# Order of the matmuls in blocks of 32 chunks: token halves one after the other instead of in turn

## The chip, the cores and the metric

One Trainium2 chip, all eight of its cores. Each core works on 2048 of the 16,384 tokens with all the weights; two cores share one of the four sequences. The metric is the device time of the slowest core in microseconds.

## The reference

The layer takes x of shape (4, 4096, 1024), normalises it to xn, and adds two branches to it.

```python
xn = _layernorm(x)                       # over 1024 features
# branch 1 ("attention"): running sums over the sequence, a context of 4096 features, two linear layers
magnitude = sigmoid(xn @ W_mag.T + b_mag) * 5.0
mem_r, mem_i = cumsum(magnitude * xn * cos_phi), cumsum(magnitude * xn * sin_phi)
...
context = concat([xn * cos_phi, xn * sin_phi, retrieved_r, retrieved_i])      # 4096 features
h = gelu((layernorm(context) * ln_g + ln_b) @ W1.T + b1)                      # 4096 -> 2048
out1 = xn + h @ W2.T + b2                                                     # 2048 -> 1024
# branch 2 (feed forward), every layer with a scale for each output
h = silu(xn @ w1.T * s1) * (xn @ w2.T * s2)                                   # 1024 -> 4096
h = gelu(h @ h1.T * s)                                                        # 4096 -> 4096
h = gelu(h @ h2.T * s)                                                        # 4096 -> 4096
out2 = h @ w3.T * s3                                                          # 4096 -> 1024
y = x + out1 + out2
```

## The kernel before, in words

**Tiling.** Features lie on the 128 partitions, tokens on the free axis. A core's 2048 tokens are done in two passes (`ps`) of 1024 tokens (`M`), and a matmul takes 128 input features (a chunk, `k`) by 128 output features, with 512 tokens (`C`) moving; so each weight tile is used for two halves `h` of the pass, h = 0 and h = 1. Activations of 4096 features by 1024 tokens fill one of two buffers, `hA` (read through `cA(k, h)`) or `hB` (`cB(k, h)`).

**Stages of a pass, in TensorE's order.** F (L567 to L593): the first layer's two weights, 64 pairs of groups of eight matmuls; each group of eight goes to one PSUM bank (L585). H1 and H2 (L596 to L626): 64 blocks, t = 0 to 63; a block makes 128 output features out of 32 chunks, 64 matmuls (L613). H1 reads `hA` and writes `hB`, H2 the reverse. W3 (L629 to L645): 8 blocks of 32 chunks, the output layer of branch 2. W1 (L648 to L670): 16 blocks of 32 chunks that read the normalised context in `hB` (L661). W2 (L672 to L686): 8 blocks of 16 chunks (L683).

**A block of 32 chunks before the change.** For each chunk both halves in turn: chunk 0 with h = 0 into bank `2p`, chunk 0 with h = 1 into bank `2p + 1`, chunk 1 with h = 0, and so on; `p` is the parity of the block, so four banks serve two blocks. Each matmul has its own weight load. The block's weights are two halves of 16 chunks of 512 KB each; `w_landed` (L493) waits for a half.

**Between blocks.** Before its first matmul a block waits until the block two before it has been read out of its banks, both halves (L599, L632, L634, L651, L653). After a block of H1 or H2 TensorE may do side work for branch 1: a group of eight matmuls for the magnitude or the query (`side_group`, L507), sums for the layer norms (L515, L517, L548, L552).

**Events.** TensorE counts on the semaphore `mm`; `mm_at[st, ps, m, e]` (L206 to L217) is the count at event e of block m. Before, e = 0 comes with chunk 15, h = 1 (matmul 32 of 64), e = 1 with chunk 31, h = 0 (matmul 63), e = 2 with chunk 31, h = 1 (matmul 64).

**Who waits for them.** ScalarE's gelu reads a bank of H1 and H2 (L843) or of W1 (L877) for each half, and between the blocks does the side work (tanh, sines, logarithms, squares). VectorE reads the banks of W3 (L1236) and of W2 (L1251); between two blocks of W3 it normalises four chunks of the context (`normalise`, L1136: L1139, L1141 and L1143), and chunks 28 to 31 after the last block of W3 (L1238). Block 0 of W1 waits for `v_nrm` chunk by chunk (L659); block 0 of H1, of H2 (t = 32) and of W3 likewise wait chunk by chunk for what the stage before made (L609, L611, L641).

**Weights' queue.** POOL issues all weights in order through four slots of 512 KB in `wst` (`slot_in` L441, `half_in` L449, the DMA on L451): the load for half i waits for the event that frees the slot of half i - 4. The side weights go the same queue into `wsd` (L455 to L461).

**SP's queue.** In W3: for block 0 and 1 the residual is loaded; after H2's last event (L390) eight loads of 1 MB bring the context back to `hB` (L392); then for each block the result is stored (L397) and the residual for the block two later is loaded into the same buffer (`load_r`, L373).

Of the kernel before, what the change touches and what calls it, by code (L numbers as in the profile page):

```python
# [116 lines left out]
def build_program():  # L117
# [139 lines left out]
    def cA(m, h):  # L257
        return hA[:, m * M + h * C:m * M + (h + 1) * C]
# [45 lines left out]
    def gel_at(ps, t):  # L304

        return ps * 160 + 2 * t
# [129 lines left out]
    @block.gpsimd  # L436
    def _(gpsimd):
        free_at = []
        sides = [0]

        def slot_in(after):  # L441

            i = len(free_at)
            if i >= 4:
                gpsimd.wait_ge(mm, free_at[i - 4])
            free_at.append(after)
            return i % 4

        def half_in(wd, IN, m, half, after):  # L449
            s = slot_in(after)  # L450
            gpsimd.dma_start(out=wst[:, s * 2048:(s + 1) * 2048],  # L451
                             in_=ap3(wd, m * 128 * IN + half * 2048, [[IN, 128], [1, 2048]])
                             ).then_inc(ld_w[s], 16)

        def side_in(nm, b):  # L455
            n = sides[0]
            sides[0] += 1
            if n >= 2:
                gpsimd.wait_ge(mm_side, n - 1)
            gpsimd.dma_start(out=wsd[:, (n % 2) * 1024:(n % 2 + 1) * 1024],  # L460
                             in_=ap3(dr[nm], b * 128 * D, [[D, 128], [1, D]])).then_inc(ld_ws[n % 2], 16)  # L461

        for ps in range(2):
            for m in range(32):
                s = slot_in(mm_at["F", ps, m, 1, 1])
                for w, nm in enumerate(("fw1_t", "fw2_t")):
                    gpsimd.dma_start(out=wst[:, s * 2048 + w * 1024:s * 2048 + (w + 1) * 1024],
                                     in_=ap3(dr[nm], m * 128 * D, [[D, 128], [1, D]])).then_inc(ld_w[s], 16)
                if ps == 0 and prev_of(m) is not None:
                    side_in("wmag_t", prev_of(m) % 8)  # L470
            for h in range(64):
                st, nm = (("H1", "h1_t"), ("H2", "h2_t"))[h // 32]
                for half in range(2):
                    half_in(dr[nm], DH, h % 32, half, mm_at[st, ps, h % 32, 2 * half])
                if ps == 0 and prev_of(32 + h) is not None:
                    side_in("wmag_t", prev_of(32 + h) % 8)
                d = own_d(ps, h)
                if 0 <= d < 32:
                    side_in("wq_t" if d % 2 else "wmag_t", d // 2 % 8)
            for st, nm, count in (("W3", "w3_t", 8), ("W1", "w1_t", 16)):  # L480
                for m in range(count):
                    for half in range(2):
                        half_in(dr[nm], DH, m, half, mm_at[st, ps, m, 2 * half])
            for m in range(8):
                half_in(dr["w2_t"], DA, m, 0, mm_at["W2", ps, m, 1])

    @block.tensor
    def _(tensor):
# [72 lines left out]
        for ps in range(2):  # L561
# [34 lines left out]
            for t in range(64):  # L596
                m, p = t % 32, t % 2
                if t >= 2:
                    tensor.wait_ge(a_gel, gel_at(ps, t - 1))  # L599
                else:  # L600
                    tensor.wait_ge(a_silu, ps * 64 + 63 + t)
                    tensor.wait_ge(v_h0, ps * 64 + 62 + 2 * t)
                for half in range(2):
                    o = w_landed(1)
                    for kk in range(16):
                        k = half * 16 + kk
                        for h in range(2):
                            if t == 0 and k >= 4:
                                tensor.wait_ge(v_h0, ps * 64 + 2 * k + h + 1)  # L609
                            elif t == 32:  # L610
                                tensor.wait_ge(a_gel, gel_at(ps, k) + h + 1)  # L611
                            src = cA(k, h) if t < 32 else cB(k, h)
                            ins = tensor.matmul(psum[2 * p + h][:, :], wst[:, o + kk * 128:o + kk * 128 + 128],  # L613
                                                src, start=(k == 0), stop=(k == 31))
                            if k == 31 or (k == 15 and h == 1):
                                ins.then_inc(mm, 1)
                if ps == 0:
                    if prev_of(32 + t) is not None:
                        prev_sig(prev_of(32 + t))
                    if cast_of(31 + t):  # L620
                        ln1_sums(*cast_of(31 + t))
                d = own_d(ps, t)
                if 0 <= d < 32:
                    own_side(ps, d)
                if 4 <= d <= 34 and d % 2 == 0:
                    ln2_sums(16 * ps + d // 2 - 2)  # L626


            for m in range(8):  # L629
                p = m % 2  # L630
                if m < 2:
                    tensor.wait_ge(a_gel, gel_at(ps, 63 + m))  # L632
                else:
                    tensor.wait_ge(v_w3, ps * 16 + 2 * m - 2)  # L634
                for half in range(2):
                    o = w_landed(1)
                    for kk in range(16):
                        k = half * 16 + kk
                        for h in range(2):
                            if m == 0:  # L640
                                tensor.wait_ge(a_gel, gel_at(ps, 32 + k) + h + 1)  # L641
                            ins = tensor.matmul(psum[2 * p + h][:, :], wst[:, o + kk * 128:o + kk * 128 + 128],  # L642
                                                cA(k, h), start=(k == 0), stop=(k == 31))
                            if k == 31 or (k == 15 and h == 1):
                                ins.then_inc(mm, 1)  # L645


            for m in range(16):  # L648
                p = m % 2
                if m < 2:  # L650
                    tensor.wait_ge(v_w3, ps * 16 + 14 + 2 * m)  # L651
                else:
                    tensor.wait_ge(a_gel, gel_at(ps, 64 + m - 1))  # L653
                for half in range(2):
                    o = w_landed(1)
                    for kk in range(16):
                        k = half * 16 + kk
                        if m == 0:
                            tensor.wait_ge(v_nrm, ps * 32 + k + 1)  # L659
                        for h in range(2):  # L660
                            ins = tensor.matmul(psum[2 * p + h][:, :], wst[:, o + kk * 128:o + kk * 128 + 128],  # L661
                                                cB(k, h), start=(k == 0), stop=(k == 31))
                            if k == 31 or (k == 15 and h == 1):
                                ins.then_inc(mm, 1)
                if ps == 0:
                    if 2 <= m < 4 or 9 <= m < 11:
                        n = 6 if m < 4 else 7
                        for b in range(4):
                            ln1_sums(n, (m - (2 if n == 6 else 9)) * 4 + b)
# [19 lines left out]
    def _(scalar):  # L689
# [114 lines left out]
        for ps in range(2):  # L804
# [20 lines left out]
            for t in range(64):  # L825
# [13 lines left out]
                elif ps and t == 20:  # L839
                    scalar.wait_ge(v_h0, 128)  # L840
                for h in range(2):
                    scalar.wait_ge(mm, mm_at[st, ps, m, 1 + h])
                    scalar.activation(out=cB(m, h) if t < 32 else cA(m, h), in_=psum[2 * p + h][:, :], func=AF.Gelu,  # L843
                                      scale=col("h1s" if t < 32 else "h2s", m)).then_inc(a_gel, 1)
                if ps == 0:
# [26 lines left out]
            for m in range(16):  # L872
                need(SET_G)
                p = m % 2
                for h in range(2):
                    scalar.wait_ge(mm, mm_at["W1", ps, m, 1 + h])
                    scalar.activation(out=cA(16 + m, h), in_=psum[2 * p + h][:, :], func=AF.Gelu,  # L877
                                      bias=col("b1", m), scale=1.0).then_inc(a_gel, 1)
                if ps == 0:
# [12 lines left out]
    def _(vector):  # L892
# [278 lines left out]
        for ps in range(2):  # L1171
# [57 lines left out]
            for m in range(8):  # L1229
                if m:  # L1230
                    for c in range(4 * m - 4, 4 * m):
                        normalise(ps, c)
                vector.wait_ge(ld_r[m % 2], 16 * (ps * 8 + m // 2 + 1))
                for h in range(2):
                    vector.wait_ge(mm, mm_at["W3", ps, m, 1 + h])
                    vector.scalar_tensor_tensor(out=rhalf(m, h), in0=psum[2 * (m % 2) + h][:, :], scalar=col("s3", m),  # L1236
                                                in1=rhalf(m, h), op0=ALU.mult, op1=ALU.add).then_inc(v_w3, 1)
            for c in range(28, 32):  # L1238
# [79 lines left out]
```

## Time and profile before

| | us |
|---|---|
| median of 3 runs | 3338.15 |
| lowest, highest | 3332.42, 3966.76 |
| the profiled execution, its own time | 3337.45 |
| its span on the slowest core (core 2) | 3335.8 |
| spans of the other cores | 3304.3 to 3327.7 |

The span runs from the first to the last instruction of a core. "Busy" of TensorE counts matmuls that overlap as one stretch, and a matmul's shown duration (379 ns) is longer than its distance from the next one, since they are pipelined: the rate is to be read from starts, not from durations. The weight loads (PEld) run beside the matmuls. Some matmul records are missing from the trace, weight loads hardly any. A row of the windows gives: start and end of the stretch, its length, then busy us and (instructions) of TensorE's matmuls, its weight loads, VectorE, ScalarE and POOL, then the granted clock, the DMA engines' share and GB/s. "PEclk" is the granted clock of TensorE as a share of its full 2.4 GHz.

### The profile page before, as it was taken

How to read it: one execution, taken by the hardware profiler on the slowest of the kernel's cores; microseconds unless marked ns; L12 is line 12 of the kernel's file. 1: busy time of each engine (PE TensorE's matmuls, PEld its weight loads, DVE VectorE, ACT ScalarE, POOL GpSimd, SP SyncE). 2: the span in 40 equal slices, each digit the busy share in tenths (PEclk: the TensorE clock that was granted, in tenths of full speed). 3: DMA queues.
4: the chain of work that ended last, by engine and by line, in shares of the span. 5: the costliest groups of instructions: out<-in, count | busy, mean ns of one | idle time of the engine just before them, and what ended most of it. 6: DMA issues, size and time to landing. Idle time of an engine off the chain costs nothing.

```text
span 3335.8 us, 39849 instructions; the slowest of 8 cores (3304.3 to 3335.8 us)
## 1 busy us (share of the span) xinstructions
PE 3236.7 (97%) x14646; PEld 1463.6 (44%) x14944; DVE 1038.2 (31%) x1904; ACT 863.5 (26%) x1267; POOL 315.1 (9%) x596
## 2 busy tenths in 40 slices
PE   5999999999999999999989999999999999989999
PEld 2444444444444444444434444444444444434444
DVE  4556424334354420532212213435341000035001
ACT  3233444434344331002201113434342000000000
POOL 1111111001000000000001110101000000000000
PEclk9999999999999999999999999999999999999999
DMA  5876655556665655877674456666665444487446
GB/s 110 138 143 133 112 104 102 85 95 97 96 104 93 101 86 106 209 146 135 130 155 76 76 83 98 96 99 100 98 96 89 77 76 77 77 199 145 76 76 139
DMA packets 142030, 361.37 MB, mean 108 GB/s; under 512 B 13712, under 2 KB 30224, under 8 KB 141840
## 3 DMA queue, kind: packets, MB, share of 16 engines
q0 software_dynamic: 85248, 251.70, 47.8%
q1 hardware_dynamic: 56592, 107.10, 13.3%
q8 instruction: 124, 2.03, 0.3%
q14 instruction: 66, 0.54, 0.1%
HBM read 568.46 MB, written 41.94 MB: 183 GB/s over the span
## 4 chain that ended last, share of the span: by engine, by line
PE 88%; DMA 7%; SPq 2%; issue 1%; DVE 1%; ACT 0%; DVEq 0%; ACTq 0%
PE ps L613 53%; PE ps L661 13%; PE ps L585 12%; PE ps L507 5%; PE ps L642 3%; DMA y_fm<-alt 3%; DMA resd<-alt 2%; SPq L392 2%; DMA hB<-xp_fm 1%; PE ps L548 1%; DMA alt<-resd 1%; PE ps L552 1%; DMA hB<-x_fm 1%; PE ps L683 0%; PE ps L515 0%
## 5 line engine op out<-in xcount | busy, mean ns | idle before, releaser
L613 PE MATMUL ps<-hA,wst 128*128 128x512 bf16 x4013 | 889.5, 379 | 4.3
L613 PE MATMUL ps<-hB,wst 128*128 128x512 bf16 x4013 | 884.8, 379 | 4.3
L613 PEld LDWEIGHTS ps<-hB,wst 128*128 128x128 bf16 x4096 | 400.4, 98 | 483.7
L613 PEld LDWEIGHTS ps<-hA,wst 128*128 128x128 bf16 x4096 | 400.4, 98 | 483.7
L585 PE MATMUL ps<-xnt,wst 128*128 128x512 bf16 x2005 | 453.9, 384 | 24.2 <-ACT hB L810 9.4
L661 PE MATMUL ps<-hB,wst 128*128 128x512 bf16 x2008 | 440.9, 379 | 5.4 <-ACT hA L877 3.3
L585 PEld LDWEIGHTS ps<-xnt,wst 128*128 128x128 bf16 x2048 | 201.6, 99 | 271.5 <-issue 36.9
L661 PEld LDWEIGHTS ps<-hB,wst 128*128 128x128 bf16 x2048 | 199.9, 98 | 245.6 <-issue 4.7
L451 POOL DMA_DIRECT2D wst<-h_t x256 | 136.8, 534 | 1689.9 <-PE ps L613 1602.4
L843 ACT ACTIVATE hA<-ps,vec 128x512 bf16<-128x512 f32 x128 | 80.9, 683 | 694.9 <-PE ps L613 682.4
L642 PE MATMUL ps<-hA,wst 128*128 128x512 bf16 x1003 | 225.3, 385 | 18.9 <-DVE alt L1236 17.6
L843 ACT ACTIVATE hB<-ps,vec 128x512 bf16<-128x512 f32 x128 | 80.9, 683 | 579.5 <-PE ps L613 566.7
L696 ACT ACT_TABLE_LOAD x163 | 209.1, 1283 | 7.0 <-DVE hbm L904 4.2
L1236 DVE SCALAR_TENSOR_TENSOR alt<-ps,vec,alt 128x512 f32<-128x512 f32 x32 | 22.5, 746 | 513.7 <-PE ps L642 461.8
L1176 DVE SCALAR_TENSOR_TENSOR hA<-ps,vec,hB 128x512 bf16<-128x512 f32 x128 | 96.0, 750 | 273.8 <-PE ps L585 227.2
L810 ACT ACTIVATE hB<-ps,vec 128x512 f32<-128x512 f32 x128 | 86.9, 684 | 342.6 <-PE ps L585 334.0
L877 ACT ACTIVATE hA<-ps,vec 128x512 bf16<-128x512 f32 x64 | 40.1, 682 | 515.6 <-PE ps L661 515.6
L642 PEld LDWEIGHTS ps<-hA,wst 128*128 128x128 bf16 x1024 | 101.1, 99 | 142.7 <-issue 25.1
L1062 DVE SCALAR_TENSOR_TENSOR tP<-ps,vec,tY 128x512 f32<-128x512 f32 x32 | 24.0, 751 | 432.5 <-PE ps L507 420.0
L451 POOL DMA_DIRECT2D wst<-w_t x112 | 59.1, 528 | 748.2 <-PE ps L661 405.9
L1251 DVE TENSOR_TENSOR alt<-ps,alt 128x512 f32<-128x512 f32 x32 | 20.6, 686 | 339.9 <-PE ps L683 257.4
L507 PE MATMUL ps<-xnt,wsd 128*128 128x512 bf16 x499 | 119.8, 379 | 0.7
(150 smaller groups left out, 1915.4 us busy)
## 6 DMA issues: line engine op xcount, KB each, us to landing
wst<-h_t POOLq DMA_DIRECT2D x256, 512.0 KB, 5.2
wst<-w_t POOLq DMA_DIRECT2D x112, 512.0 KB, 7.0
wst<-fw_t POOLq DMA_DIRECT2D x128, 256.0 KB, 4.9
hB<-xp_fm SPq DMA_DIRECT2D x64, 256.0 KB, 6.2
wsd<-wmag_t POOLq DMA_DIRECT2D x64, 256.0 KB, 6.5
ctxd<-alt SPq DMA_DIRECT2D x32, 512.0 KB, 6.8
alt<-resd SPq DMA_DIRECT2D x32, 512.0 KB, 5.7
hB<-ctxd SPq DMA_DIRECT2D x16, 1024.0 KB, 27.1
```

Source lines behind the costliest of these rows:

```text
L392: sync.dma_start(out=ap3(hB, g * 4 * M, [[32 * M, 128], [M, 4], [1, M]]), in_=ap3(dr["ctxd"], g * 4 * 128 * T + ps * M, [[T, 128], [128 * ...
L451: gpsimd.dma_start(out=wst[:, s * 2048:(s + 1) * 2048], in_=ap3(wd, m * 128 * IN + half * 2048, [[IN, 128], [1, 2048]])).then_inc(ld_w[s], 16)
L507: ins = tensor.matmul(psum[bank][:, :], wsd[:, o:o + 128], mov(k), start=(k == 0), stop=(k == 7))
L585: ins = tensor.matmul(psum[bank][:, :], wst[:, o:o + 128], xn(k, h), start=(k == 0), stop=(k == 7))
L613: ins = tensor.matmul(psum[2 * p + h][:, :], wst[:, o + kk * 128:o + kk * 128 + 128], src, start=(k == 0), stop=(k == 31))
L642: ins = tensor.matmul(psum[2 * p + h][:, :], wst[:, o + kk * 128:o + kk * 128 + 128], cA(k, h), start=(k == 0), stop=(k == 31))
L661: ins = tensor.matmul(psum[2 * p + h][:, :], wst[:, o + kk * 128:o + kk * 128 + 128], cB(k, h), start=(k == 0), stop=(k == 31))
L696: scalar.preload_act_table_set(name)
L810: scalar.activation(out=silu_slot(i), in_=psum[FBANK[2 * i % 5]][:, :], func=AF.Silu, scale=col("s1", m)).then_inc(a_silu, 1)
L843: scalar.activation(out=cB(m, h) if t < 32 else cA(m, h), in_=psum[2 * p + h][:, :], func=AF.Gelu, scale=col("h1s" if t < 32 else "h2s", m ...
L877: scalar.activation(out=cA(16 + m, h), in_=psum[2 * p + h][:, :], func=AF.Gelu, bias=col("b1", m), scale=1.0).then_inc(a_gel, 1)
L1176: vector.scalar_tensor_tensor(out=cA(m, h), in0=psum[FBANK[(2 * i + 1) % 5]][:, :], scalar=col("s2", m), in1=silu_slot(i), op0=ALU.mult, o ...
```

## The change

The loops over h and over the chunks change places in the blocks of H1, H2, W3 and W1: all 32 chunks with h = 0 into bank `2p`, then all 32 with h = 1 into bank `2p + 1`. Both halves of the weights have to stay until the second round has read them. The events come now at: e = 0 with chunk 31, h = 0 (matmul 32), e = 1 with chunk 15, h = 1 (matmul 48), e = 2 with chunk 31, h = 1 (matmul 64). The slots of the weights' halves are freed by events 1 and 2 (before 0 and 2), and the readers of the banks wait for events 0 and 2 (before 1 and 2). W2 and F stay as they are.

```diff
@@ POOL: weights of H1 and H2 (W3 and W1 alike)
-                    half_in(dr[nm], DH, h % 32, half, mm_at[st, ps, h % 32, 2 * half])
+                    half_in(dr[nm], DH, h % 32, half, mm_at[st, ps, h % 32, 1 + half])
@@ TensorE: H1 and H2 (W3 alike, with its own waits)
-                for half in range(2):
-                    o = w_landed(1)
-                    for kk in range(16):
-                        k = half * 16 + kk
-                        for h in range(2):
-                            if t == 0 and k >= 4:
-                                tensor.wait_ge(v_h0, ps * 64 + 2 * k + h + 1)
-                            elif t == 32:
-                                tensor.wait_ge(a_gel, gel_at(ps, k) + h + 1)
-                            src = cA(k, h) if t < 32 else cB(k, h)
-                            ins = tensor.matmul(psum[2 * p + h][:, :], wst[:, o + kk * 128:o + kk * 128 + 128],
-                                                src, start=(k == 0), stop=(k == 31))
-                            if k == 31 or (k == 15 and h == 1):
-                                ins.then_inc(mm, 1)
+                o = [0, 0]
+                for h in range(2):
+                    for k in range(32):
+                        if h == 0 and k % 16 == 0:
+                            o[k // 16] = w_landed(1)
+                        if t == 0 and k >= 4:
+                            tensor.wait_ge(v_h0, ps * 64 + 2 * k + h + 1)
+                        elif t == 32:
+                            tensor.wait_ge(a_gel, gel_at(ps, k) + h + 1)
+                        src = cA(k, h) if t < 32 else cB(k, h)
+                        w = o[k // 16] + k % 16 * 128
+                        ins = tensor.matmul(psum[2 * p + h][:, :], wst[:, w:w + 128], src,
+                                            start=(k == 0), stop=(k == 31))
+                        if k == 31 or (k == 15 and h == 1):
+                            ins.then_inc(mm, 1)
@@ TensorE: W1, its wait for the normalised context
-                        if m == 0:
+                        if m == 0 and h == 0:
                             tensor.wait_ge(v_nrm, ps * 32 + k + 1)
@@ ScalarE: H1 and H2 (W1 alike, and VectorE for W3)
-                    scalar.wait_ge(mm, mm_at[st, ps, m, 1 + h])
+                    scalar.wait_ge(mm, mm_at[st, ps, m, 2 * h])
```

## Rows read from the trace of the kernel before

**Rows 1.** The page's head and its busy times, slowest core.

```profile
span 3335.8 us, 39849 instructions; the slowest of 8 cores (3304.3 to 3335.8 us)
...
PE 3236.7 (97%) x14646; PEld 1463.6 (44%) x14944; DVE 1038.2 (31%) x1904; ACT 863.5 (26%) x1267; POOL 315.1 (9%) x596
```

**Rows 2.** Chain that ended last: start, us, what; F and H2 of pass two.

```profile
1752.30 10.74 PE ps L585 x49
...
1763.09 10.74 PE ps L585 x49
...
2572.46 10.74 PE ps L613 x49
...
2583.25 10.74 PE ps L613 x49
```

**Rows 3.** Windows, core 2: W3; F, H2 and W3 of pass two.

```profile
1322.20:1443.20 121.00, 112.77 (x502) 50.61 (x512) 61.23 (x98) 1.26 (x2) 8.44 (x16) 0.96 0.85 195
...
1743.10:1964.00 220.90, 219.83 (x997) 99.81 (x1018) 47.65 (x64) 43.28 (x63) 31.12 (x59) 0.99 0.48 80
...
2447.00:2929.00 482.00, 479.65 (x2190) 218.27 (x2233) 40.72 (x81) 76.26 (x114) 36.93 (x70) 1.00 0.50 82
2929.00:3051.80 122.80, 112.18 (x503) 50.48 (x512) 61.13 (x98) 1.26 (x2) 8.44 (x16) 0.96 0.85 196
```

**Rows 4.** Waits of TensorE: us in total, times, longest.

```profile
PE ps L515 <- DVE sqs L915: 23.0, 9, 9.8
PE ps L642 <- DVE alt L1236: 17.6, 2, 10.1
...
PE ps L661 <- ACT hA L877: 3.3, 4, 0.8
```

**Rows 5.** Groups by line: one of the two weight load groups of L613.

```profile
L613 PEld LDWEIGHTS ps<-hB,wst 128*128 128x128 bf16 x4096 | 400.4, 98 | 483.7
```

**Rows 6.** Windows, core 2: 13 us behind the stall in W3, columns as above.

```profile
1387.00:1400.00 13.00, 12.95 (x51) 5.44 (x51) 10.54 (x18) 0.00 (x0) 0.53 (x1) 0.85 0.48 110
```

**Rows 7.** Timeline of ScalarE: a pair of gelus in H2, [idle before <-releaser].

```profile
1059.54 1.26 ACT L843 ACTIVATE hA<-ps,vec 128x512 bf16<-128x512 f32 x2 [5.59 <-PE ps L613]
```

**Rows 8.** The line L451: its weight loads, from issue to landing.

```profile
DMA to landing us min/median/max: 5.0/5.3/12.2
```

**Rows 9.** Timelines of TensorE and VectorE where W1 starts, both passes.

```profile
1443.24 7.07 PE L661 MATMUL ps<-hB,wst 128*128 128x512 bf16 x32
...
1443.29 1.41 DVE L1236 SCALAR_TENSOR_TENSOR alt<-ps,vec,alt 128x512 f32<-128x512 f32 x2 [4.20 <-PE ps L642]
...
1446.20 0.55 DVE L1143 TENSOR_SCALAR hB<-hB,vec 128x1024 bf16<-128x1024 bf16 x1
...
1448.25 0.55 DVE L1143 TENSOR_SCALAR hB<-hB,vec 128x1024 bf16<-128x1024 bf16 x1
...
1450.30 0.54 DVE L1143 TENSOR_SCALAR hB<-hB,vec 128x1024 bf16<-128x1024 bf16 x1
...
1452.35 0.55 DVE L1143 TENSOR_SCALAR hB<-hB,vec 128x1024 bf16<-128x1024 bf16 x1
...
3051.81 8.36 PE L661 MATMUL ps<-hB,wst 128*128 128x512 bf16 x37
...
3051.87 1.41 DVE L1236 SCALAR_TENSOR_TENSOR alt<-ps,vec,alt 128x512 f32<-128x512 f32 x2 [4.20 <-PE ps L642]
```

**Rows 10.** Chain that ended last, in W3 of pass one.

```profile
1345.47 32.65 DMA resd<-alt
...
1378.18 5.06 DMA alt<-resd
...
1384.07 0.75 DVE alt L1236
...
1385.07 1.44 PE ps L642 x3
```

**Rows 11.** Windows, core 5: W3 of pass one, columns as above.

```profile
1322.20:1443.20 121.00, 121.00 (x562) 54.90 (x561) 71.15 (x115) 3.16 (x5) 9.41 (x18) 1.00 0.89 205
```

More of the change, by code:

```diff
@@ L482, in _ @@
                     for half in range(2):
-                        half_in(dr[nm], DH, m, half, mm_at[st, ps, m, 2 * half])
+                        half_in(dr[nm], DH, m, half, mm_at[st, ps, m, 1 + half])
             for m in range(8):
@@ L634, in _ @@
                     tensor.wait_ge(v_w3, ps * 16 + 2 * m - 2)
[L635 to L639, printed above, removed]
-                            if m == 0:
[L641 to L645, printed above, removed]
+                o = [0, 0]
+                for h in range(2):
+                    for k in range(32):
+                        if h == 0 and k % 16 == 0:
+                            o[k // 16] = w_landed(1)
+                        if m == 0:
+                            tensor.wait_ge(a_gel, gel_at(ps, 32 + k) + h + 1)
+                        w = o[k // 16] + k % 16 * 128
+                        ins = tensor.matmul(psum[2 * p + h][:, :], wst[:, w:w + 128], cA(k, h),
+                                            start=(k == 0), stop=(k == 31))
+                        if k == 31 or (k == 15 and h == 1):
+                            ins.then_inc(mm, 1)
             for m in range(16):
@@ L653, in _ @@
                     tensor.wait_ge(a_gel, gel_at(ps, 64 + m - 1))
[L654 to L658, printed above, removed]
-                            tensor.wait_ge(v_nrm, ps * 32 + k + 1)
[L660 to L664, printed above, removed]
+                o = [0, 0]
+                for h in range(2):
+                    for k in range(32):
+                        if h == 0 and k % 16 == 0:
+                            o[k // 16] = w_landed(1)
+                        if m == 0 and h == 0:
+                            tensor.wait_ge(v_nrm, ps * 32 + k + 1)
+                        w = o[k // 16] + k % 16 * 128
+                        ins = tensor.matmul(psum[2 * p + h][:, :], wst[:, w:w + 128], cB(k, h),
+                                            start=(k == 0), stop=(k == 31))
+                        if k == 31 or (k == 15 and h == 1):
+                            ins.then_inc(mm, 1)
                 if ps == 0:
@@ L875, in _ @@
                 for h in range(2):
-                    scalar.wait_ge(mm, mm_at["W1", ps, m, 1 + h])
+                    scalar.wait_ge(mm, mm_at["W1", ps, m, 2 * h])
                     scalar.activation(out=cA(16 + m, h), in_=psum[2 * p + h][:, :], func=AF.Gelu,
@@ L1234, in _ @@
                 for h in range(2):
-                    vector.wait_ge(mm, mm_at["W3", ps, m, 1 + h])
+                    vector.wait_ge(mm, mm_at["W3", ps, m, 2 * h])
                     vector.scalar_tensor_tensor(out=rhalf(m, h), in0=psum[2 * (m % 2) + h][:, :], scalar=col("s3", m),
```

## The prediction

> **What bounds the kernel now.** I read the page's head and busy times first: the slowest core spans 3335.8 us and TensorE is busy for 3236.7 of them (97%) [rows 1]. The reader is to see that the whole reserve is some 100 us, and that the change touches only the order of TensorE's instructions. Next the pace. A busy TensorE can still be slow, so I took it from the chain that ended last, in which unbroken stretches of matmuls stand one behind the other. In the hidden layers (L613, two banks in turn before the change) two pieces of 49 matmuls plus the next start are 2583.25 - 2572.46 = 10.79 us apart, 50 matmuls, so 215.8 ns each; in the first layer (L585, eight matmuls in a row into one bank, each with other weights) 1763.09 - 1752.30 = 10.79 us as well [rows 2]. Then the windows by stage: 482.0 us of the second layer of the second pass hold 2233 weight loads, 2233 x 0.2158 = 481.9 us, at a granted clock of 1.00 [rows 3]: no idle time at all stands there. So in the stages with 32 chunks nothing is to be won inside a block. Last the waits of TensorE: 23.0 us at L515 (the layer norm sums, mostly at the start of the kernel), 17.6 us at L642 for VectorE's L1236, 3.3 us at L661 for ScalarE's L877 [rows 4]. The change can move time only there, in a new wait, or in the pace.
>
> **The change part by part.** Own time of the profiled execution: 3337.45 us, 1.65 us more than its span; the median of the three runs is 3338.15 us, 0.7 us above it. I work out a difference and put it on the median.
>
> *Count of instructions.* 64 + 8 + 16 blocks of 32 chunks in each of two passes, 64 matmuls each: 88 x 2 x 64 = 11,264 matmuls, before and after, each with its own weight load before and after (4096 weight loads from this buffer and as many from the other stand at L613 for its 8192 matmuls, though neighbours used the same weights [rows 5]). Nothing is added or removed; three increments a block stay three.
>
> *Pace.* Before, neighbours alternate between two banks and share weights; after, 32 matmuls in a row go to one bank, each with new weights. The nearest row is L585, which is exactly that stream, at 215.8 ns against 215.8 [rows 2], with a granted clock of 0.99 in its 220.9 us of the second pass [rows 3]. I take 0. As the lower bound I also take 0, because both streams run at the same rate with no idle time; the upper one is a row at a lower granted clock, 0.85, in which 51 weight loads take 13.0 us, 255 ns each [rows 6]: (255 - 215.8) x 11,264 = +441 us. The L585 row is the near one; the 441 us stay for a rival.
>
> *The activation of the first half.* ScalarE (or VectorE in the output layer) may read bank h = 0 after 32 matmuls instead of 63: 31 x 0.2158 = 6.7 us sooner. Nobody on TensorE waits for it: a block waits for both halves of the block two before it, and ScalarE sits 5.6 us idle before its pair at L843 even behind its side work [rows 7]. The second half's event stays at the block's end, so the later of the two is not sooner. After the end there is one evacuation to do and not two, which frees the engine one instruction earlier (0.66 us, the distance of two at L1236, below). Worth 0 where TensorE doesn't wait.
>
> *Weights.* The slot of half 0 is released after 48 matmuls, not 32, 16 x 0.2158 = 3.45 us later; the second half's slot at the end as before, but it is needed after 16 matmuls of its block instead of 32, 3.45 us sooner. From release to need there were 96 matmuls, 20.7 us; now 80, 17.3 us. Landing takes 5.3 us in the middle and 12.2 at most [rows 8]. POOL's queue holds behind such a wait the second half's load and the side weights, all released later still. Cost 0. If the cover were gone: two loads are now 3.45 us apart instead of 6.9, and if the later waits for the whole of the earlier, it lands 12.2 + (12.2 - 3.45) = 20.9 us after its release, 3.7 us late in that block. That could be only where the DMA engines are full, in the output layer (DMA share 0.85 [rows 3]).
>
> *Starts of stages.* A stage's first block waits chunk by chunk for what the stage before made. Chunk 31 is now needed after 31 matmuls and not after 62: 6.7 us after the start instead of 13.4. For the two hidden layers and the output layer the last chunk's first half is ready half a block before the stage starts, and the last chunk's second half is still asked for at the block's end: 0. In the W1 stage (L661) it isn't so. There VectorE normalises chunks 28 to 31 only after the last evacuation of the output layer. The rows [rows 9]: TensorE begins at 1443.24, VectorE's last pair at 1443.29, and the chunks' last operations end at 1446.20 + 0.55 = 1446.75, 1448.80, 1450.84 and 1452.90. After the change VectorE has only one evacuation left (-0.66: 1.41 for two, less 0.75 for one): 1446.09, 1448.14, 1450.18, 1452.24. From the end of a VectorE operation to TensorE's start a wait costs 0.25 us (1384.82 to 1385.07 in [rows 10]). Needed are they at 1443.24 + 28 x 0.2158 = 1449.28, 1449.50, 1449.71, 1449.93. Chunk 30 comes at 1450.43, 0.72 us late; chunk 31 at 1452.49, 2.56 us late in all. In the second pass the same two instructions stand 0.06 us apart in the same way (3051.81 and 3051.87 [rows 9]): 2.56 again. Sum **+5.1 us**. Bounds: 0 if the starts fall otherwise, and 2 x (2.56 + 0.66) = 6.4 if the evacuation is no sooner. Is it given back later? The next waits (L515, L661, then W2's loads and stores) are each released by a chain that TensorE's own last block starts, so they move along with it: I count all of it.
>
> *The output layer's stall.* TensorE waits 7.5 us ahead of block 4, until 1385.07. Back along the chain: VectorE's L1236 at 1384.07, the load that landed at 1383.24, the store issued at 1345.47 that took 32.65 us [rows 10]. In SP's program that store stands behind the eight context loads (L392), and these wait for the end of the second hidden layer (L390). None of it begins with an event that the change moves; TensorE waits for both halves of block 2, long done. 0. But the stall is one of DMA traffic: one core had none in this stage (121.0 us of 121.0 busy at a clock of 1.00 [rows 11]), the slowest was busy for 112.8 at 0.96 [rows 3]. Eight blocks are 8 x 64 x 0.2158 = 110.5 us; the stage took 121.0, and 122.8 in the second pass [rows 3], so 10.5 + 12.3 = 22.8 us are lost. The number of weight loads in the window stays at about 8 (a pair in 13.8 us instead of one in 6.9), so I take 0, with -22.8 as the lower end and about +12 as the upper (late weights of 3.7 us in four blocks of two passes are 29.6 us, of which the stall of 17.6 swallows its part).
>
> The Trainium skill, "Perfetto Trace Analysis", section "Matmul Optimizations", asks that all eight PSUM banks be used; that speaks against 32 matmuls into one bank. The trace doesn't bear it out for the pace, since L585 with one bank keeps 215.8 ns; by the rule the sum would be above mine, by the row it stays.
>
> Sum: 3338.15 + 5.1 = 3343.3 us.
>
> **The rivals.**
> A. *The weights' traffic decides (slower within 2%).* Pairs of loads collide in the output layer, by the bound above +12, with the W1 wait +17: 3355 us. For: a DMA share of 0.85 and landings of up to 12.2 us. Against: the median landing is 5.3.
> B. *The output layer's stall goes.* The first evacuation is earlier and the loads fall into other gaps: -22.8 + 5.1 = -17.7, 3320 us. For: one core without it [rows 11]. Against: the chain behind it starts elsewhere.
> C. *The clock (slower by over 2%).* 32 new weights in a row, in all 11,264 matmuls, make the chip grant less clock. The place is every block of 32 chunks; at the row's 255 ns the time is 3338 + 5 + 441 = 3784 us, and it decides from a loss of 67 us, 5.9 ns a matmul, a granted clock of about 0.97 over those stages. For: the highest of the three runs took 3966.76 us, and no row here says what took that time. Against: 220.9 us of the same stream on this core at 0.99 [rows 3] and 215.8 ns.
> D. *Alternating banks was the brake (faster).* If taking banks in turn made the clock fall, its end would give that back. These stages stand at 1.00 with 481.9 of 482.0 us filled [rows 3], so it would give 0 and at most the 100 us of [rows 1]: 3240 us. The Trainium skill tells of such a brake in "TensorE: Matmul & The Clock Gate", section "A second HAM failure mode: psum-queue depth-cycling"; the trace disagrees here.
>
> **How the numbers follow.** Forecast 0.80, A 0.08, B 0.06, C 0.05, D 0.01. The range takes in the neighbourhood of A and most of B's: 3326 to 3362 us (down from 3343 by most of the 22.8, up by 12 and a few us for the slowest core changing). About 2% of the time, 67 us, is what a measurement can tell from no change. Faster by over that needs D: 0.01; slower needs C: 0.05; within it 0.94.
>
> **What would show it right or wrong.** In the profile after: L613 and L661 pieces again 10.79 us for 50 matmuls, and a granted clock of 1.00 in the second layer; a new row of TensorE's waits, L661 (now with VectorE's L1143), about 2.6 us twice with single waits of 0.7 and 2; ScalarE's L843 in ones and not in pairs, the h = 0 one in mid block or right after the side work; POOL's weight loads 3.45 and 10.4 us apart in turn; L642's wait still behind L1236, somewhere in 0 to 20 us. A pace other than 215.8 ns would make the prediction wrong, or a wait for weights in the hidden layers, where I count none.

## The result, and the profile after

Over 20 executions of each kernel on the same chips the changed kernel takes 3342.07 us in the median and the one before 3335.29 us. These medians hold some executions that took over 1.5% longer than the fastest (9 of 20 before; 5 of 20 after, with a lower granted clock on one die), and every ratio in this document is taken from the others alone: here their means are 3331.4 us before and 3340.0 us after. The ratio is 1.0026, with an interval of 1.0017 to 1.0035. That is 8.7 us more, between 5.7 and 11.7 us: slower, clear of noise, and far within 2%.

TensorE's waits in the changed kernel, core 7 (its slowest), us in total, times and longest:

```profile
PE ps L515 <- DVE sqs L918: 22.9, 10, 9.6
PE ps L644 <- DVE alt L1239: 15.3, 2, 8.7
...
PE ps L664 <- DVE hB L1146: 4.7, 4, 1.7
```

The first two answer to L515 and L642 in [rows 4]; the third is new. L664 is W1, L1146 the last operation of `normalise`: 4.7 us in four waits, two at each start of W1. The timeline of TensorE and that of VectorE show both waits of pass one:

```profile
1442.08 6.64 PE L664 MATMUL ps<-hB,wst 128*128 128x512 bf16 x30
1449.39 0.38 PE L664 MATMUL ps<-hB,wst 128*128 128x512 bf16 x1 [0.68 <-DVE hB L1146]
1451.44 3.83 PE L664 MATMUL ps<-hB,wst 128*128 128x512 bf16 x17 [1.68 <-DVE hB L1146]
```

```profile
1442.35 0.75 DVE L1239 SCALAR_TENSOR_TENSOR alt<-ps,vec,alt 128x512 f32<-128x512 f32 x1 [4.20 <-PE ps L644]
...
1444.60 0.55 DVE L1146 TENSOR_SCALAR hB<-hB,vec 128x1024 bf16<-128x1024 bf16 x1
...
1448.70 0.55 DVE L1146 TENSOR_SCALAR hB<-hB,vec 128x1024 bf16<-128x1024 bf16 x1
...
1450.75 0.55 DVE L1146 TENSOR_SCALAR hB<-hB,vec 128x1024 bf16<-128x1024 bf16 x1
```

Read against [rows 9]: 30 matmuls (chunks 0 to 29 of h = 0) run through, then chunk 30 starts at 1449.39, 0.14 us after VectorE's third operation ends at 1449.25, and chunk 31 at 1451.44, 0.14 us after 1451.30. Before the change the same place holds one unbroken piece of 189 recorded matmuls:

```profile
1443.24 41.60 PE L661 MATMUL ps<-hB,wst 128*128 128x512 bf16 x189
```

VectorE has one evacuation left at the end, as forecast (x1, 0.75 us, for x2, 1.41).

Where the stages begin and end can be had to 0.01 us from the first matmul of each in the timeline. W1 took 231.9 us in pass one and 221.01 in pass two on all eight cores before. Now it takes 234.58 and 223.69: 2.7 us more each time. On cores 1 and 6 pass one took 236.18 and 236.06, 1.5 to 1.6 us more again. The hidden layers take what they took in both passes. The two hidden layers of pass two show it best; the first matmul of H1 and the first of W3, core 7 after:

```profile
1969.47 41.60 PE L614 MATMUL ps<-hA,wst 128*128 128x512 bf16 x192
...
2932.95 55.42 PE L644 MATMUL ps<-hA,wst 128*128 128x512 bf16 x256
```

2932.95 - 1969.47 = 963.48 us. Before the change it is 963.48 us on the slowest core too, and 963.47 or 963.48 on every core of both kernels. The windows say the same: the stretch of [rows 3] in H2 of pass two has 482.0 of 482.0 us busy at a granted clock of 1.00:

```profile
2447.00:2929.00 482.00, 482.00 (x2235) 218.48 (x2233) 40.97 (x81) 82.24 (x116) 36.92 (x70) 1.00 0.53 82
```

ScalarE's gelus come singly, the first of a block in mid block, where [rows 7] had pairs:

```profile
2441.97 0.69 ACT L846 ACTIVATE hB<-ps,vec 128x512 bf16<-128x512 f32 x1 [6.06 <-PE ps L614]
2448.88 0.69 ACT L846 ACTIVATE hB<-ps,vec 128x512 bf16<-128x512 f32 x1 [6.22 <-PE ps L614]
```

The weights' loads come in pairs 3.46 us apart. They land a little later: the medians of the eight cores were 5.3 to 6.0 us before and are 5.7 to 6.3 us now, the longest landing of any core is 14.1 us (core 6). The issues and, below them, the landings on core 7:

```profile
1331.60 0.53 POOL L451 DMA_DIRECT2D wst<-w_t  x1 [9.83 <-PE ps L644]
1335.06 0.53 POOL L451 DMA_DIRECT2D wst<-w_t  x1 [2.93 <-PE ps L644]
1345.42 0.53 POOL L451 DMA_DIRECT2D wst<-w_t  x1 [9.83 <-PE ps L644]
```

```profile
DMA to landing us min/median/max: 5.0/6.3/12.1
```

No core of the changed kernel has a wait of TensorE for weights. So the theory to test was: the order of the matmuls costs and gives nothing, and the new wait at W1's two starts is the whole cost. The rivals: the pairs of loads (traffic), and the pace or clock of the new order.

### The profile page after: what moved, and what is told of

It reads as the page before. It is cut to its first block, busy times and chain, and to the rows that moved or that the text cites. A ratio compares the mean times of both kernels' runs of the same rounds, so it can differ in the third digit from the quotient of the medians.

```text
span 3338.2 us, 40147 instructions; the slowest of 8 cores (3305.2 to 3338.2 us)
## 1 busy us (share of the span) xinstructions
PE 3251.5 (97%) x14944; PEld 1464.4 (44%) x14944; DVE 1038.6 (31%) x1904; ACT 879.7 (26%) x1267; POOL 313.6 (9%) x596
## 4 chain that ended last, share of the span: by engine, by line
PE 87%; DMA 7%; SPq 2%; DVE 2%; issue 1%; ACT 1%; DVEq 0%; ACTq 0%
PE ps L614 53%; PE ps L664 13%; PE ps L585 11%; PE ps L507 5%; PE ps L644 3%; DMA y_fm<-alt 3%; SPq L392 2%; DMA resd<-alt 2%; DMA hB<-xp_fm 1%; PE ps L548 1%; DMA alt<-resd 1%; PE ps L552 1%; DMA hB<-x_fm 1%; PE ps L686 0%; PE ps L515 0%
## 5 line engine op out<-in xcount | busy, mean ns | idle before, releaser
L585 PE MATMUL ps<-xnt,wst 128*128 128x512 bf16 x2048 | 454.2, 383 | 23.4 <-ACT hB L813 9.7
L664 PE MATMUL ps<-hB,wst 128*128 128x512 bf16 x2048 | 443.6, 379 | 8.1 <-DVE hB L1146 4.7
L585 PEld LDWEIGHTS ps<-xnt,wst 128*128 128x128 bf16 x2048 | 201.3, 98 | 271.6 <-issue 36.2
L664 PEld LDWEIGHTS ps<-hB,wst 128*128 128x128 bf16 x2048 | 200.0, 98 | 250.8 <-issue 10.9
L451 POOL DMA_DIRECT2D wst<-h_t x256 | 135.1, 528 | 1691.2 <-PE ps L614 1620.6
L846 ACT ACTIVATE hA<-ps,vec 128x512 bf16<-128x512 f32 x128 | 88.0, 687 | 682.9 <-PE ps L614 682.7
L644 PE MATMUL ps<-hA,wst 128*128 128x512 bf16 x1024 | 226.4, 385 | 15.3 <-DVE alt L1239 15.3
L846 ACT ACTIVATE hB<-ps,vec 128x512 bf16<-128x512 f32 x128 | 88.0, 687 | 556.1 <-PE ps L614 555.9
L880 ACT ACTIVATE hA<-ps,vec 128x512 bf16<-128x512 f32 x64 | 42.7, 685 | 517.9 <-PE ps L664 517.9
L644 PEld LDWEIGHTS ps<-hA,wst 128*128 128x128 bf16 x1024 | 101.2, 99 | 140.2 <-issue 22.7
L451 POOL DMA_DIRECT2D wst<-w_t x112 | 59.2, 528 | 751.0 <-PE ps L664 421.0
```

The lines of the kernel that those rows point to most:

```text
L451: gpsimd.dma_start(out=wst[:, s * 2048:(s + 1) * 2048], in_=ap3(wd, m * 128 * IN + half * 2048, [[IN, 128], [1, 2048]])).then_inc(ld_w[s], 16)
L585: ins = tensor.matmul(psum[bank][:, :], wst[:, o:o + 128], xn(k, h), start=(k == 0), stop=(k == 7))
L644: ins = tensor.matmul(psum[2 * p + h][:, :], wst[:, w:w + 128], cA(k, h), start=(k == 0), stop=(k == 31))
L664: ins = tensor.matmul(psum[2 * p + h][:, :], wst[:, w:w + 128], cB(k, h), start=(k == 0), stop=(k == 31))
```

## Experiments

**Chunks 28 to 31 ahead of the last evacuation.** The order of the change stays; VectorE does the four chunks in its idle time.

```diff
-                    for c in range(4 * m - 4, 4 * m):
+                    for c in range(4 * m - 4, 4 * m if m < 7 else 32):
                         normalise(ps, c)
...
-            for c in range(28, 32):
-                normalise(ps, c)
```

> The changed kernel, but VectorE normalises chunks 28 to 31 ahead of the last evacuation of the output layer (it sat idle 4.2 us there), so that they are ready when block 0 of W1 asks for them. Theory (the new wait at W1's start is the cost, 4.7 us of waiting and 5.3 us in the stages' lengths): TensorE's waits at L664 for VectorE's L1146 go from 4.7 us to 0, the W1 stage takes 231.9 us in pass one and 221.0 in pass two as before the change, and the time is 5.3 us below the changed kernel: a ratio to before of 1.0010, between 0.9995 and 1.0025. Rival (the pairs of weight loads make the 3 to 9 us): the waits go but the ratio stays at 1.002 or above, with the surplus in the output layer. Rival (pace): the W1 stage stays longer than 231.9 and 221.0 us although nothing waits.

Ratio to before 1.0000 (0.9990 to 1.0009), within the stated range and 0.001 below its middle. The wait is gone from the list of every core, and W1 takes 231.9 and 221.01 us. VectorE's timeline on core 2 shows the last chunk done before the evacuation that it used to follow:

```profile
1448.47 0.55 DVE L1146 TENSOR_SCALAR hB<-hB,vec 128x1024 bf16<-128x1024 bf16 x1
1448.93 1.40 DVE L1239 SCALAR_TENSOR_TENSOR alt<-ps,vec,alt 128x512 f32<-128x512 f32 x2
```

W1 starts there at 1445.40, and chunk 31 is asked for at 1445.40 + 31 x 0.2158 = 1452.09, 3.07 us after 1449.02. With this one edit no loss can be told from none.

**Only block 0 of W1 in the old order.** The other 15 blocks of W1 and all other stages keep the new one. The events of that block, for which POOL and ScalarE wait, go back to the old ones with it (not shown).

```diff
             for m in range(16):
...
+                if m == 0:
+                    for half in range(2):
+                        o = w_landed(1)
+                        for kk in range(16):
+                            k = half * 16 + kk
+                            tensor.wait_ge(v_nrm, ps * 32 + k + 1)
+                            for h in range(2):
+                                ins = tensor.matmul(...)
+                    continue
```

> The changed kernel, only block 0 of W1 (one of 16 in each pass, 128 of 11,264 matmuls) takes its chunks with both halves in turn as before. Theory: the wait for chunks 30 and 31 is gone, W1 takes 231.9 and 221.0 us, ratio 1.0010 (0.9995 to 1.0025) as in e1, by another way. Rival (traffic or pace): ratio stays at 1.0026, since 99% of the new order is left.

Ratio 0.9996 (0.9986 to 1.0007); W1 again 231.9 and 221.0 us. A second way to the same end: 99% of the new order is left, with its pairs of loads, so neither the pace nor the traffic of the order carries the loss.

**The old order with the late release of half 0.** This has the pairs of loads without the new order of matmuls; the edit stands in H1 and H2, in W3 and in W1.

```diff
-                            if k == 31 or (k == 15 and h == 1):
+                            if k == 31 or (k == 23 and h == 1):
                                 ins.then_inc(mm, 1)
```

> The kernel before with its order of matmuls, but the weights' slot of half 0 is freed after 48 matmuls and not after 32 (the increment sits on chunk 23 instead of 15), so POOL's loads come in pairs 3.45 us apart as in the changed kernel. Theory: landings grow from 5.3 to about 6.3 us in the middle, TensorE has no new wait, ratio 1.000 within 0.001. Rival (traffic): ratio 1.001 to 1.002, the rest of the 8.7 us that the W1 wait leaves open, with longer stalls at L642 on all cores together than the 78.7 us of before.

Ratio 0.9999 (0.9987 to 1.0012); the rival had 1.001 to 1.002, of which the interval leaves the lowest part. Landings 5.0/5.8/11.5 us on core 2. TensorE's waits at L642, summed over the cores, are 68.3 us against 78.7 before the change: not longer. W1 takes 231.9 and 221.0 us here too, but for pass one on two cores: 233.6 us on core 4 and 232.6 on core 7, where TensorE waited 1.5 and 0.5 us for ScalarE ahead of a later block. In the changed kernel no core waits there. Together with the experiment ahead of this one, whose loads come in pairs too, this leaves the traffic rival nothing to stand on.

**The new order in the two hidden layers alone.**

> The new order in the two hidden layers alone (8192 of the 11,264 matmuls); output layer and W1 in the order before. Theory: no wait is added, the hidden layers keep 215.8 ns a matmul, ratio 1.000 within 0.001. Rival (pace or clock): most of the loss stays, ratio 1.002 or more. Rival (traffic): W3 has loads spread evenly again, so 1.000 too; with e2 this tells it from the theory.

(The edit is the change itself, in H1 and H2 alone.) Ratio 1.0006 (0.9994 to 1.0018), pass two's hidden layers 963.48 us on every core. No loss that can be told from none, with 8192 of the 11,264 matmuls in the new order. The pace rival falls, for these stages to 0.01 us.

**Dose: eight chunks late, in the new order and in the old.** VectorE leaves chunks 24 to 31 for after the last evacuation.

```diff
-                    for c in range(4 * m - 4, 4 * m):
+                    for c in range(4 * m - 4, 4 * m if m < 7 else 24):
...
-            for c in range(28, 32):
+            for c in range(24, 32):
```

> Dose: the changed kernel, but VectorE leaves eight chunks (24 to 31) and not four for after the last evacuation of the output layer; four more at 2.05 us each. Theory: chunk 31 comes 8.2 us later still, so the W1 stage grows from 231.9 by 2.67 + 8.2 = 10.9 to 242.8 us in pass one and from 221.0 to 231.9 in pass two, a little more where the granted clock falls behind the longer waits (1.5 us and more); ratio to before 1.0065 to 1.009. Rival (the wait is not what costs): stages longer, but the time grows by less than 10 us over before.

> The same dose in the order before. There chunk 31 is asked for after 62 matmuls, 13.4 us after the start. Theory: it comes 1461.35 against 1456.62 on the clock of the trace before, 4.7 us late, W1 takes 236.6 and 225.8 us, ratio 1.003; so the same work of VectorE costs 6.1 us a pass less than in the new order, which is 29 to 31 matmuls' time. Rival: equal stages in both orders.

The old order has the same edit at its own lines. New order: ratio 1.0081 (1.0058 to 1.0104, from two executions). Old order: 1.0040 (1.0022 to 1.0057). TensorE's timeline on core 0 of the new order, from W1's first matmul to chunk 31:

```profile
1421.86 5.78 PE L664 MATMUL ps<-hB,wst 128*128 128x512 bf16 x26
...
1439.42 20.89 PE L664 MATMUL ps<-hB,wst 128*128 128x512 bf16 x85 [1.46 <-DVE hB L1146]
```

and on core 0 of the old order:

```profile
1443.00 12.68 PE L661 MATMUL ps<-hB,wst 128*128 128x512 bf16 x57
...
1461.01 19.36 PE L661 MATMUL ps<-hB,wst 128*128 128x512 bf16 x77 [1.04 <-DVE hB L1143]
```

Chunk 31 starts 17.56 us after the first matmul in the new order, where 6.69 us of work stand before it: 10.87 us late, as expected (10.9). In the old order 18.01 us with 13.38 us of work: 4.63 late (expected 4.7). The stages, though, grew by more: W1 of pass one took 244.7 to 245.7 us (12.8 to 13.8 more, 10.9 expected) and 238.1 to 238.9 us (6.2 to 7.0 more, 4.7 expected); in pass two it was 12.5 to 13.2 and 6.0 to 6.8 more. Of each stage some 1.5 to 3 us are not waiting. The windows right behind the last wait say what they are; core 0, new order and then old order:

```profile
1439.40:1446.00 6.60, 6.52 (x21) 2.62 (x23) 1.02 (x3) 0.69 (x1) 0.25 (x1) 0.70 0.00 1
```

```profile
1461.00:1466.00 5.00, 4.99 (x13) 1.77 (x14) 1.00 (x3) 2.93 (x5) 0.53 (x1) 0.52 0.44 68
```

The mean granted clock is 0.70 over 6.6 us and 0.52 over 5 us: part of each stretch ran at the lower of the two levels, 1.2 GHz of 2.4. That loses 0.30 x 6.6 = 2.0 us and 0.48 x 5 = 2.4 us, and these stages are 244.7 - 231.9 - 10.87 = 2.0 us and 238.9 - 231.9 - 4.63 = 2.4 us longer than their waits explain. So a wait at the start of W1 can have two prices: its own length, and matmuls at a lower clock behind it.

**The context loads on ScalarE's queue, in the old order and in the new.** This aims at the stall at L642, which hides small differences, since it falls on other cores in each execution. Ahead of the loads ScalarE also waits for the context's stores, as SP did (not shown).

```diff
-            sync.wait_ge(mm, mm_at["H2", ps, 31, 2])
-            for g in range(8):
-                sync.dma_start(...)
+            scalar.wait_ge(mm, mm_at["H2", ps, 31, 2])
+            for g in range(8):
+                scalar.dma_start(...)
```

> The kernel before, but the eight context loads of 1 MB are issued on ScalarE's queue, so that SP's store and load of the residual don't stand behind them. Theory on the output layer's stall (a matter of order in the queue): TensorE's wait at L642 (0 to 17.6 us over the cores) goes to 0 or nearly so, the output layer takes 110.5 us in both passes on all cores, the slowest core gains 10 to 20 us, ratio 0.994 to 0.997. Rival (the DMA engines are full, whatever the queue): the store still lands late, stalls and ratio stay.

> The changed kernel with both repairs: chunks 28 to 31 normalised ahead of the last evacuation, context loads on ScalarE's queue. Theory: as the kernel before with the context loads on ScalarE's queue (0.994 to 0.997), since the order of the matmuls then costs and gives nothing. Rival (the order of the matmuls is worth something once the stalls are gone): a ratio that differs from that kernel's by more than 0.002.

Old order: 0.9957 (0.9937 to 0.9976, from two executions). New order with this and with the early chunks: 0.9956 (0.9941 to 0.9971). In both W3 takes 110.5 us in both passes on all eight cores, so the stall is gone. SP's timeline on core 2 of the old order:

```profile
1328.25 0.32 SPq L392 DMA_DIRECT2D resd<-alt  x1
1339.57 0.32 SPq L377 DMA_DIRECT2D alt<-resd  x1
```

The load of the residual, which waits for the store's landing, goes out 11.3 us after the store was issued; in [rows 10] the store alone took 32.65 us. W3's window on that core, 110.5 us long:

```profile
1312.90:1423.40 110.50, 110.50 (x514) 50.09 (x513) 61.32 (x98) 1.27 (x2) 8.45 (x16) 1.00 0.93 215
```

The DMA engines are fuller (0.93) than in the stage before the edit (0.85 over 121.0 us [rows 3]), and 0.93 x 110.5 = 0.85 x 121.0 = 103 us: the same work in less time. So the stall was one of the order in SP's queue, not of the engines' capacity. The Trainium skill ("DMA: Bandwidth & Descriptors", section "Queues, rings and completion order") says that each engine takes turns between the queues that it has work for, while it takes up the descriptors of one queue in order; the 32.65 and the 11.3 us agree with that. With the stall gone in both orders, 0.9957 and 0.9956, each known to about 0.002, show no worth of the order itself.

**The new wait without the stall.** The changed kernel with the context loads on ScalarE's queue, once as it is and once with the early chunks.

> The changed kernel with the context loads on ScalarE's queue and nothing else, so that the new wait at W1's start stands alone, without the output layer's stall that hides differences behind the slowest core's luck. Theory: the output layer takes 110.5 us on all cores, W1 234.6 and 223.7 us (1.5 us more where the granted clock falls), ratio 0.9956 + 2 x 2.67 / 3335 = 0.9972, between 0.996 and 0.9985, that is 5.3 us above its neighbour in this call. Rival (the change costs 8.7 us, as the first comparison's middle has it, so some 3 us more than the wait): 0.9982, 8.7 us above the neighbour.

> The neighbour of the kernel above on the same chip: the changed kernel with both repairs once more, in more rounds. Theory: 0.9956 as before, W1 231.9 and 221.0 us. It carries the difference between a start of W1 with and without the wait.

Without the early chunks 0.9970 (0.9955 to 0.9985), against 0.9947 (0.9934 to 0.9961) with them: 0.0023 or 7.7 us between them, where the theory had 5.3 and the rival 8.7. By themselves the ratios don't tell these apart. The stages do. W1 took 234.6 us in pass one only on core 3; on the seven other cores it took 236.0 to 236.3 us, and in pass two 223.7 on seven cores and 225.4 on one. Core 2, timeline and the window that follows:

```profile
1433.88 6.64 PE L659 MATMUL ps<-hB,wst 128*128 128x512 bf16 x30
1441.20 0.38 PE L659 MATMUL ps<-hB,wst 128*128 128x512 bf16 x1 [0.68 <-DVE hB L1149]
1443.25 32.06 PE L659 MATMUL ps<-hB,wst 128*128 128x512 bf16 x137 [1.68 <-DVE hB L1149]
```

```profile
1443.00:1475.00 32.00, 31.59 (x137) 14.11 (x141) 1.29 (x4) 2.93 (x5) 2.11 (x4) 0.95 0.63 132
```

Two waits of 0.68 and 1.68 us with one matmul between them, then a mean granted clock of 0.95 over 32 us: 5% of 32 us is 1.6 us, and the stage is 236.3 - 234.6 = 1.7 us longer than on core 3. That such waits need not do it shows on core 7 of the changed kernel, in the 32 us behind its last wait (1451.44 above):

```profile
1451.40:1483.40 32.00, 31.95 (x149) 14.54 (x150) 1.19 (x3) 2.93 (x5) 2.11 (x4) 1.00 0.63 132
```

In the other kernel of the pair the same stretch is free of both: 231.9 and 221.0 us on all cores.

## Why the prediction held, and where it was short

The forecast was +5.1 us and a time of 3343.3 us; measured are +8.7 (5.7 to 11.7) and a median of 3342.07. The direction, the place and the mechanism were those of the forecast, the size was too small: 5.1 lies below the interval. That the time itself agrees within 1.3 us is luck. The forecast was put on a median of three executions, 3338.15 us, which is 2.9 us above the median of twenty.

- *Pace, 0.* Right: 963.48 us in pass two's hidden layers on all cores, before and after. The row it rested on, L585, has eight matmuls in a row into one bank; 32 in a row measured the same. Nothing in the profiles speaks for the rival by which the clock falls (C), nor for the one by which alternation was a brake (D): the clock stood at 1.00 already. The Trainium skill ("Perfetto Trace Analysis", section "Matmul Optimizations") asks for all eight PSUM banks. The blocks use four in both kernels, so no run here tests eight; that one bank for 32 matmuls costs nothing against two in turn, the 963.48 us show.
- *Earlier activations, 0.* Right. They come earlier and nobody waited for them.
- *Weights, 0.* Right. No wait; landings of up to 14.1 us within the 17.3 us that are left. The late release alone measured 0.9999. Rival A, which put +12 us here, falls.
- *Starts of the hidden layers and of W3, 0.* Right: no wait stands there.
- *Start of W1, 2.56 us each.* Right in place and nearly in size: 0.68 and 1.68 us of waiting, 2.67 us in the length of the stage, so 5.3 for 5.1. Two small errors nearly cancel. The forecast let VectorE's last work begin 0.05 us after TensorE's first matmul of W1, as in [rows 9]; but there the first of a pair begins, which waits for matmul 63, and the evacuation that is left waits for matmul 64. It begins at 1442.35, 0.27 us after 1442.08, so 0.22 later, one matmul. From VectorE's end to TensorE's start it is 0.14 us where the forecast took 0.25, so 0.11 less. 2.56 + 0.22 - 0.11 = 2.67.
- *Given back later, nothing.* Right for the hidden layers, to 0.01 us. F and W2 differ from core to core by up to 10 us in both kernels; their means over the cores are 265.8 and 66.3 us in pass one for 266.6 and 67.0 before, which is no gain that can be told from none in one profile of each.
- *The term that failed* is what the same step left out: after the wait I set TensorE going at full clock. On some cores the granted clock falls behind the two waits, for 1.4 to 1.7 us a start: in 2 of 16 starts in the changed kernel's profile, in 8 of 16 in its sister with the context loads on ScalarE's queue. The rows ahead of the forecast had this effect already, behind W3's stall (a clock of 0.85 in [rows 6]), and I used that row for a rival only. With it the sum is 5.3 us for no fallen start and 8.6 for a core that has two.
- *The output layer's stall, 0.* Right in that it isn't moved: 0 to 15.6 us on the cores at L644 for 0 to 17.6 at L642. Rival B, that it goes, falls; it goes when the context loads leave SP's queue.

What stays open: on core 7, the slowest of the changed kernel's profile, the clock didn't fall at W1's starts, and two fallen starts in 16 are 0.4 us a core on average. So the middle of 8.7 us is some 3 us above 5.3 and the fallen clock's share. The interval reaches down to 5.7, so this may be noise of the slowest core; that wasn't settled. Each of the two repairs of the wait brings the ratio back to 1.000, within 0.001, so nothing outside that wait and what follows on it is needed to explain the loss.

The kernel that beats both: the context loads on ScalarE's queue, with either order (0.9957 and 0.9956); in the new order the four chunks have to be normalised earlier as well.

## What to carry to other kernels

Turning a loop so that one half of the outputs is finished first doesn't only finish it sooner, it also asks for the last input sooner: here in 31 matmuls, 6.7 us, and not in 62, 13.4 us. Look at each stage's first block for the producer that was just in time, and move that producer into its idle time. An earlier event is worth nothing where the consumer waits for the pair; and a stall that differs from core to core (0 to 18 us) can hide a change of 5, so compare the lengths of stages, not only the time.

## What the runs showed of the hardware that I had not expected

- Two idle times of TensorE of 0.68 and 1.68 us with one matmul between them can be followed by a fallen clock: 0.95 over the next 32 us, 1.6 us lost. On other cores the same two idle times left it at 1.00. It fell in 10 of 32 starts of W1. What decides between them, no row here shows.
- The hidden layers of one pass (4096 matmuls in 64 blocks, and the side work between them), with weights that change at each matmul and 32 matmuls in a row into one bank, take to 0.01 us in 963.48 as long as with two banks in turn and each weight tile used twice running.
- Eight loads of 1 MB in one queue made a store of 512 KB behind them take 32.65 us; with the loads on another engine's queue, on the same DMA engines, store and hand-over took 11.3 us, while the median landing of the loads themselves went from 27.1 to 32.1 us on the same core (20.5 to 27.4 us over the cores, then 22.6 to 38.9 us).
- Left open: the mean over the eight cores' spans, in the executions that the ratios use, was 3317.9 us before, and 3313.9, 3315.3 and 3314.1 us in the three kernels measured beside it with paired loads in W3 (early chunks, late release, old first block), but 3321.5 us with pairs in the hidden layers alone. The slowest core, which is the metric, shows nothing of it (ratios 0.9996 to 1.0006). One profile of each puts part of it in W2 of pass one, 65.1, 64.5 and 63.4 us in the mean over the cores for 67.0 before and 67.8 with pairs in the hidden layers alone. Why, no run here shows.
